# A graph layer with residual and layer norm: four buffers in place of two for the further edge windows, and branches ahead of the waits

**Profile.** The page is one execution under the profiler, slowest core; times in us unless marked ns, Lnnn a source line. Parts: engine busy times, 40 slices in busy tenths (PEclk is TensorE's granted clock), DMA queues, the critical chain, the costliest instruction groups (busy, mean ns, idle before and its releaser), DMA issues.

```text
span 2645.0 us, 62600 instructions
## 1 busy us (share of the span) xinstructions
PE 2525.4 (95%) x11786; PEld 2085.6 (79%) x11787; DVE 1446.5 (55%) x2972; ACT 1560.9 (59%) x2649; POOL 573.7 (22%) x994
## 2 busy tenths in 40 slices
PE   4588889999999999999999999999999999999997
PEld 3576678888888888888888888888888888888886
DVE  4344455656556555555555555555555555555554
ACT  2234456666666666666666666666666666666664
POOL 3222122222222222221121121112112111211211
PEclk6788899999999999999999999999999999999999
DMA  4344335454545445344434434444443444344342
GB/s 126 95 131 134 123 135 186 132 186 135 183 134 176 160 147 178 129 153 167 144 137 167 158 132 154 167 144 138 163 161 133 150 167 150 134 160 167 132 146 74
DMA packets 187084, 389.06 MB, mean 147 GB/s; under 512 B 54392, under 2 KB 54392, under 8 KB 174496
## 3 DMA queue, kind: packets, MB, share of 16 engines
q1 hardware_dynamic: 111888, 209.23, 22.9%
q0 software_dynamic: 23600, 77.12, 10.3%
q10 hardware_dynamic: 51568, 102.41, 10.3%
HBM read 286.53 MB, written 102.86 MB: 147 GB/s over the span
## 4 chain that ended last, share of the span: by engine, by line
PE 93%; DMA 2%; DVEq 1%; issue 1%; DVE 1%; ACT 1%; SPq 0%; ACTq 0%; POOLq 0%; POOL 0%
PE ps_g L787 83%; PE ps_hT L787 10%; DMA side_odd_gath<-in_x,side_odd_rec 1%; DVEq L236 1%; DMA side_odd_rec<-by_dst 1%; DVE side_odd_lo L667 0%; ACT side_odd_hi L453 0%; DMA following<-in_edges 0%; ACTq L236 0%; PE ps_g L768 0%; SPq L236 0%; ACT ps_g L483 0%; SPq L330 0%; DVE side_odd_local L660 0%; PE ps_g L778 0%
## 5 line engine op out<-in xcount | busy, mean ns | idle before, releaser
L787 PE MATMUL ps_g<-w_hi,hid_hi 128*128 128x512 f32 x1564 | 625.1, 400 | 0.0
L787 PE MATMUL ps_g<-hT_hi,w_hi 128*128 128x512 f32 x1568 | 620.3, 396 | 1.4 <-DVE hT_lo L681 1.4
L787 PE MATMUL ps_g<-w_hi,hid_lo 128*128 128x512 f32 x1564 | 620.7, 397 | 0.0
L787 PE MATMUL ps_g<-hT_hi,w_lo 128*128 128x512 f32 x1568 | 620.7, 396 | 0.0
L787 PE MATMUL ps_g<-hT_lo,w_hi 128*128 128x512 f32 x1568 | 619.7, 395 | 0.0
L787 PE MATMUL ps_g<-w_lo,hid_hi 128*128 128x512 f32 x1564 | 618.6, 396 | 0.0
L482 ACT ACTIVATE hid_hi<-ps_g,b_col 128x512 fp32r<-128x512 f32 x392 | 269.4, 687 | 488.8 <-PE ps_g L787 488.7
L687 DVE TENSOR_TENSOR hid_lo<-ps_g,hid_hi 128x512 fp32r<-128x512 f32 x392 | 269.9, 689 | 443.4 <-ACT ps_g L483 443.4
L472 ACT CAST hT_hi<-ps_hT 128x512 fp32r<-128x512 f32 x392 | 210.6, 589 | 328.1 <-PE ps_hT L787 312.4
L697 DVE SCALAR_TENSOR_TENSOR rows<-ps_g,rows 128x512 f32 (+1 forms) x391 | 269.7, 690 | 233.7 <-PE ps_g L787 198.3
L681 DVE TENSOR_TENSOR hT_lo<-ps_hT,hT_hi 128x512 fp32r<-128x512 f32 x392 | 252.6, 686 | 261.0 <-ACT hT_hi L472 261.0
(11 more groups left out here) (84 smaller groups left out, 2176.4 us busy)
## 6 DMA issues: line engine op xcount, KB each, us to landing
xT_in<-in_xT SPq DMA_DIRECT2D x98, 1024.0 KB, 7.3
rows<-in_x SPq DMA_DIRECT2D x97, 1024.0 KB, 5.4
out<-rows ACTq DMA_DIRECT2D x97, 1024.0 KB, 4.7
side_base_rec<-by_dst SPq DMA_DIRECT2D x196, 1.0 KB, 1.7
side_base_gath<-in_x,side_base_rec POOLq DMA_INDIRECT x196, 3.5
rows<-in_W SPq DMA_DIRECT2D x2, 1024.0 KB, 9.1
side_even_rec<-by_dst SPq DMA_DIRECT2D x77, 1.0 KB, 1.7
side_even_gath<-in_x,side_even_rec POOLq DMA_INDIRECT x77, 5.6
```

Of the source, the lines that this page charges most:

```text
L787: return nc.tensor.matmul(out_, a, b, start=start, stop=stop, skip_group_check=True)
```

**Timings so far.**

| | before |
|---|---|
| median of three runs | 2647.22 us |
| the profiled execution's own time | 2646.83 us |
| its span in the trace | 2645.0 us |
| TensorE (PE) busy | 2525.4 us, 95% |
| DVE busy | 1446.5 us, 55% |
| ACT busy | 1560.9 us, 59% |
| GpSimd (POOL) busy | 573.7 us, 22% |
| chain that ended last | PE 93% |
| mean granted TensorE clock | 0.972 |

**Task.**

```python
agg = jax.ops.segment_sum(x[src], dst, num_segments=N_NODES)
h = x + agg
h = jax.nn.relu(h @ W1 + b1)
h = h @ W2 + b2
return layernorm(x + jax.nn.relu(h), axis=-1)

src = jax.random.randint(..., (25000,), 0, 50000, jnp.int32)
dst = jnp.minimum((50000 * jax.random.uniform(..., (25000,)) ** 2.0).astype(jnp.int32), 49999)
```

**Change tried.** Each half group has four buffers for further windows, `more0` to `more3`, in place of `even` and `odd`. `first_further` now handles up to four further windows in nested branches, and it is called where the one was handled before; `rest_further` handles only the windows from the fifth on. The number of further windows of each half group is read once per group, at the head of each engine's group body. The table of uses has four parts in place of three, and the number of further windows is kept in a row of its own. On TensorE the further windows of a half group come ahead of its base window, and the branch on them ahead of the waits. On GpSimd both base windows are gathered ahead of the further ones.

```diff
@@ -20,6 +20,8 @@
 ROUND_SHIFT = PER_WINDOW.bit_length() - 1
 RING = 4
 XT_RING = 2
+MORE = 4
+MORE_SHIFT = MORE.bit_length() - 1
 NO_NODE = 65536.0
 EPS = 1e-5
 NORM_STEPS = 2
...
@@ -65,8 +67,9 @@
 
 
     def __init__(self, name, D, sb, sem):
-        self.base, self.even, self.odd = (Slot(f"{name}_{kind}", D, sb, sem) for kind in ("base", "even", "odd"))
-        self.slots = (self.base, self.even, self.odd)
+        self.base = Slot(f"{name}_base", D, sb, sem)
+        self.more = [Slot(f"{name}_more{i}", D, sb, sem) for i in range(MORE)]
+        self.slots = (self.base, *self.more)
 
 
 def gnn_layer(nc, x, xT, edges, W1, b1, W2, b2, consts, edge_no, in_piece, out):
...
@@ -230,38 +234,39 @@
             eng.wait_ge(semaphore, value)
             eng.sem_inc(passed, 1)
 
-        def table(eng, kind, s, g):
-
-            at = (kind * UNITS + s) * P
-            return eng.value_load(uses_row[0:1, bass.ds(g + at, 1)], min_val=0, max_val=1 << 20)
-
-        def even_uses(eng, s, g):
-            return table(eng, 0, s, g), table(eng, 0, s, g + 1)
-
-        def odd_uses(eng, s, g):
-            return table(eng, 1, s, g), table(eng, 1, s, g + 1)
+        def uses_so_far(eng, i, s, g):
+
+            return eng.value_load(uses_row[0:1, bass.ds(g + (i * UNITS + s) * P, 1)], min_val=0, max_val=1 << 20)
 
         def if_unsorted(eng):
 
             eng.wait_ge(order_known, 1)
             return eng.If(eng.value_load(unsorted[0:1, 0:1], min_val=0, max_val=n_sort) > 0)
 
-        def first_further(eng, s, g, work):
-
-            c0, c1 = even_uses(eng, s, g)
-            with eng.If(c1 > c0):
-                work(sides[s].even, c0, 1)
-
-        def rest_further(eng, s, g, work):
-
-            f0, f1 = odd_uses(eng, s, g)
-            with eng.If(f1 > f0):
-                lead = table(eng, 2, s, g) + 1
-                c1 = table(eng, 0, s, g + 1)
-                with eng.Fori(f0, f1) as f:
-                    work(sides[s].odd, f, (f - f0) * 2 + 2)
-                    with eng.If(c1 > f + lead):
-                        work(sides[s].even, f + lead, (f - f0) * 2 + 3)
+        def further_windows(eng, g):
+
+            return [eng.value_load(n_further[0:1, bass.ds(g + s * P, 1)], min_val=0, max_val=1 << 20)
+                    for s in range(UNITS)]
+
+        def first_further(eng, s, g, n, work, i=0):
+
+            with eng.If(n[s] > i):
+                work(sides[s].more[i], uses_so_far(eng, i, s, g), i + 1)
+                if i + 1 < MORE:
+                    first_further(eng, s, g, n, work, i + 1)
+
+        def rest_further(eng, s, g, n, work):
+
+            with eng.If(n[s] > MORE):
+                used = [uses_so_far(eng, i, s, g) for i in range(MORE)]
+                turns = uses_so_far(eng, 0, s, g + 1) - used[0]
+                with eng.Fori(1, turns) as turn:
+                    for i in range(MORE):
+                        if i == 0:
+                            work(sides[s].more[0], turn + used[0], turn * MORE + 1)
+                        else:
+                            with eng.If(n[s] > turn * MORE + i):
+                                work(sides[s].more[i], turn + used[i], turn * MORE + i + 1)
 
         block = ctx.enter_context(nc.Block())
 
...
@@ -336,10 +341,11 @@
                     load_window(s, g)(sides[s].base, g, 0)
                 if isinstance(g, int) and g == 0:
                     sp.wait_ge(table_ready, 2)
+                n = further_windows(sp, g)
                 for s in range(UNITS):
-                    first_further(sp, s, g, load_window(s, g))
+                    first_further(sp, s, g, n, load_window(s, g))
                 for s in range(UNITS):
-                    rest_further(sp, s, g, load_window(s, g))
+                    rest_further(sp, s, g, n, load_window(s, g))
 
             load_xT(0)
             sp.wait_ge(table_ready, 1)
...
@@ -419,13 +425,15 @@
                 nc.gpsimd.tensor_scalar(shift[0:r, 0:n], t, -1.0, 0.0, ALU.mult, ALU.add).then_inc(norm_ready, 1)
 
             def gather_group(g, factors=True):
+                n = further_windows(pool, g)
                 for s in range(UNITS):
                     gather(sides[s].base, g)
-                    first_further(pool, s, g, gather)
+                for s in range(UNITS):
+                    first_further(pool, s, g, n, gather)
                 if factors:
                     norm_factors(g - 2, FULL)
                 for s in range(UNITS):
-                    rest_further(pool, s, g, gather)
+                    rest_further(pool, s, g, n, gather)
 
             gather_group(0, factors=False)
             gather_group(1, factors=False)
...
@@ -506,25 +514,27 @@
                 act.dma_start(out[bass.ds(g * TILES * P, r * n), :].rearrange("(j p) d -> p j d", p=r),
                               rows[0:r, bass.ds((g % RING) * TILES, n), :]).then_inc(stored, 16)
 
-            def first_windows(s, g):
+            def first_windows(s, g, n):
                 split_hi(sides[s].base, g)
-                first_further(act, s, g, split_hi)
+                first_further(act, s, g, n, split_hi)
 
             def body(g, shape, then, after, first_group=False):
+                if then:
+                    n = further_windows(act, g + 1)
                 hidden(g, shape, 0)
                 if not first_group:
                     seed_g2(g, 2)
                 if then:
-                    first_windows(0, g + 1)
+                    first_windows(0, g + 1, n)
                 hidden(g, shape, 1)
                 if not first_group:
                     seed_g2(g, 0)
                 if then:
-                    first_windows(1, g + 1)
+                    first_windows(1, g + 1, n)
                 hidden(g, shape, 2)
                 hidden(g, shape, 3)
                 if then:
-                    rest_further(act, 0, g + 1, split_hi)
+                    rest_further(act, 0, g + 1, n, split_hi)
                     drain_hT(0, g + 1)
                     seed_hT(1, g + 1)
                 if not first_group:
...
@@ -635,17 +646,22 @@
             U = UNITS * P
             step(nc.vector.scalar_tensor_tensor(n_gran[:, :], ps_g1[0][0:1, U:2 * U], float(PER_WINDOW - 1),
                                                 start_row[0:1, :], ALU.add, ALU.subtract))
-            nc.vector.tensor_scalar(further[:, 0:U], n_gran[:, :], float(PER_WINDOW), None, ALU.max)
-            step(nc.vector.tensor_scalar(further[:, U:2 * U], n_gran[:, :], float(PER_WINDOW), float(-PER_WINDOW),
+            step(nc.vector.tensor_scalar(further[:, :], n_gran[:, :], float(PER_WINDOW), float(-PER_WINDOW),
                                          ALU.max, ALU.add))
-            step(nc.vector.tensor_scalar(uses[:, :], further[:, :], ROUND_SHIFT + 1, None, ALU.arith_shift_right))
+            for i in range(MORE):
+                last = nc.vector.tensor_scalar(uses[:, i * U:(i + 1) * U], further[:, :],
+                                               float(PER_WINDOW * (MORE - 1 - i)), None, ALU.add)
+            step(last)
+            step(nc.vector.tensor_scalar(uses[:, :], uses[:, :], ROUND_SHIFT + MORE_SHIFT, None,
+                                         ALU.arith_shift_right))
             nc.vector.tensor_copy(uses_f[:, :], uses[:, :]).then_inc(counted, 1)
+            nc.vector.tensor_scalar(n_further[:, :], further[:, :], ROUND_SHIFT, None, ALU.arith_shift_right)
             dve.wait_ge(turned, 1)
-            nc.vector.tensor_copy(uses_col[:, :], ps_g2[0][:, 0:2 * UNITS]).then_inc(turned_read, 1)
+            nc.vector.tensor_copy(uses_col[:, :], ps_g2[0][:, 0:MORE * UNITS]).then_inc(turned_read, 1)
             dve.wait_ge(rowed, 1)
-            step(nc.vector.tensor_copy(uses_row[0:1, 0:2 * U], ps_g2[1][0:1, :]))
-            nc.vector.tensor_tensor(uses_row[0:1, 2 * U:3 * U], uses_row[0:1, 0:U], uses_row[0:1, U:2 * U],
-                                    ALU.subtract).then_inc(table_ready, 1)
+            for i in range(2):
+                last = nc.vector.tensor_copy(uses_row[0:1, i * D:(i + 1) * D], ps_g2[1 + i][0:1, :])
+            last.then_inc(table_ready, 1)
 
             dve.wait_ge(w_hi_ready, 2)
             for i in range(2):
...
@@ -669,9 +685,9 @@
 
                 return work
 
-            def first_windows(s, g):
+            def first_windows(s, g, n):
                 place(s, g)(sides[s].base, g)
-                first_further(dve, s, g, place(s, g))
+                first_further(dve, s, g, n, place(s, g))
 
             def drain_hT(s, g):
 
...
@@ -717,16 +733,18 @@
                                                 ALU.add).then_inc(norm_step, 1)
 
             def body(g, shape, then, after, first_group=False):
+                if then:
+                    n = further_windows(dve, g + 1)
                 hidden(g, shape, 0)
                 if then:
-                    first_windows(0, g + 1)
+                    first_windows(0, g + 1, n)
```

(75 more changed lines are left out.)

**Predicted.** TensorE was taken to bound the kernel, leaving gains only before 400 us. From 2647 us, 24 for group 0, 47 for later stalls and 30 for the clock came off, 10 of costs went on: 2556 us, range 2538 to 2588.

**Effect.** Change in run time: -3.1%.

The changed kernel takes 2564.31 us (median of four runs, 2562.99 to 2565.53), the kernel before 2647.47 us in the same comparison. The ratio is 0.9687, with a 95% interval from 0.9673 to 0.9701: 83.2 us faster.

What follows compares the result with a forecast made beforehand.

Steps and rivals of the forecast that it cites:

- TensorE bounds the kernel: From 400 us on TensorE has no gap and the full granted clock, so the change can only win before that.
- The later stalls: Waits of TensorE for an odd window's low part after group 0's first product: 13 with 47 us, nearly all go.
- The clock: Granted TensorE clock lost around the later stalls: near 2.9 us each, taken as 2.3 for each of 13, 30 us gained.
- Group 0: Start of the kernel: with four windows in flight the first product moves from 107.97 to near 84 us, gaining 24 us.
- The larger tables: Setup ahead of group 0: setting up the larger tables costs about 2.5 us more.
- a round of four: In group 0, four windows take about as long as two, 7.0 us: 13 windows in about 26 us instead of 45.
- a wait of 7.0 us: In group 0, the other half group goes without its 7.04 us wait.
- crowded DVE: Densest groups: DVE places up to five windows, near 1.4 us each, between hidden products; second products wait, costing 6 us.
- the clock's start: Cost set against the gains: 4 us for the slow start of TensorE's clock.
- The way to slower: Branches and table loads ahead of half groups open 1.1 us TensorE gaps, 216 us in all, about 2760 us; slower 0.03.
- Four buffers: Half groups with up to four further windows are prepared beforehand, between hidden products; only group 0's two need more.

**Why the prediction was right, and which terms were off.**

The change made the kernel 83.2 us faster (2647.5 to 2564.3 us), where 2556 us was predicted, from 2538 to 2588. The main cause: a half group's edges come in windows of 128, and where it has two or more beyond its base window, TensorE no longer waits for the low part of the second one, because ACT and DVE now prepare that window between the hidden tiles and not after the last of them. Behind the first product of group 0 its idle time fell from 46.9 to 4.7 us, and its busy time for the same 11,588 matmuls from 2476.2 to 2454.8 us, mostly since its clock no longer falls around each stall. That is 63.6 us; the other 19.4 us come from group 0.

Two runs divide the 63.6 us. With the windows prepared late again, on ACT and DVE alone, the kernel took 2600.5 us, 36.2 us more. With the reads of the table put back at these windows as well it took 2633.5 us, another 33.0 us, and the stretch behind the first product was as long as in the kernel before (2527.6 against 2523.1 us). Behind the first product the two steps are 33.6 and 34.5 us; together they are 4.5 us more than the 63.6 us, as the stalls came back a little longer than they had been (51.1 us of idle time against 46.9). So the late preparation cost what it did by two things in a row: the place of the work behind the last hidden tile, and 2.4 to 2.5 us in which DVE read four table values into registers and branched before its first operation. What each would be worth alone depends on the other: a window prepared early should be off TensorE's path even with the four reads in front of it, but that was not run.

Point by point:

- *TensorE bounds the kernel, and only the part before 400 us can win.* Right. From 120 us to the last matmul the changed kernel has no gap at all, and from 375 us on both run at a granted clock of 1.00.
- *The later stalls: 13 with 47 us, nearly all go.* Right in the main: all 13 went, one new stall came, and the idle time fell by 42.2 us. The new one, 4.67 us, is at the fifth further window of group 1, the one half group behind group 0 with more than four. The prediction had named only the two half groups of group 0 as needing more than four buffers. That window's gather was issued at 98.03 us and ACT could split it only at 106.06 us, 8.0 us later, against a median of 3.6 us; a load of 1 MB had been issued at 97.68 us. That this load delayed it wasn't tested.
- *The clock: 2.3 us for each of 13 stalls, 30 us.* The mechanism was right and the size too large: the busy time fell by 21.4 us, about 1.8 us for each of the 12 stalls by which the two kernels differ. The term was read off as the share of clock missing over a whole stretch of 25 us, but the clock is partly missing while TensorE stands still, and there it costs nothing that the stall does not cost already. In the kernel before, one stall and the matmuls behind it:

```profile
250.30:254.50 4.20, 0.00 (x0) 0.00 (x1) 1.64 (x4) 0.62 (x1) 2.13 (x3) 0.88 0.35 80
254.50:260.30 5.80, 5.77 (x20) 5.12 (x21) 1.29 (x2) 2.39 (x5) 2.84 (x3) 0.50 0.59 169
```

From 108 to 375 us the granted clocks (0.79, 0.89 and 0.90 over 32, 60 and 175 us) add up to 30.8 us missing, close to the 30 us predicted; of these 5.8 us lie inside the 13 stalls, and the changed kernel still misses 3.5 us itself (0.89 from 88.6 to 120 us). That leaves 21.5 us. Behind the stall shown, matmuls of 512 columns start 0.43 us apart, at the level of 1.2 GHz, until 260.2 us, and then 0.233 us apart, at the level of 2.4 GHz. The stalls of the second half groups between 140 and 240 us were shorter (2.84 to 3.28 us); the clock was 1.00 through them, the first four matmuls behind them took 0.71 us instead of 1.20, and only about 1 us later it fell. The Trainium skill, in "TensorE: Matmul & The Clock Gate", Part 1, has two levels only, 1.2 and 2.4 GHz, which these spacings fit to within a tenth.

- *Group 0: first product near 84 us, a gain of 24 us.* It starts at 88.59 us, a gain of 19.4 us. Two steps of this term failed. The larger tables were put at 2.5 us; the matmuls behind the finished table start at 26.54 us instead of 21.16 us, 5.4 us later, since the small matmuls that turn the tables, twice as many, take 7.1 us instead of 2.9 us and start 1.0 us later. And the 13 further windows of the first half group were to take 26 us instead of 45, with a round of four as quick as a round of two. They took 33 us, from 39.0 to 72.2 us, because between the first four and the next four TensorE waited 10.7 us: those stood behind the first four windows of the other half group on SyncE, GpSimd, ACT and DVE. Taking one half group after the other in group 0 removed this gap and put two of 5.4 and 5.5 us into the second half group; that kernel took 2566.5 us. So the order was not what bounds group 0, and what bounds it stays open. That the term missed by only 4.6 us is in part luck: behind the first half group only a wait of 7.0 us had been counted as gained, and there the way to the first product fell from 30.1 us (77.9 to 107.97) to 16.4 us (72.2 to 88.59), 13.7 us.
- *Against it, 6 us for crowded DVE and 4 us for the clock's start.* Neither appeared. In no group does TensorE wait for a hidden tile's low part at the second products; a further window takes DVE about 1.1 us in group 1 of the changed kernel, where 1.4 us was assumed. And the granted clock was 0.99 already from 80 to 100 us, where the first products start.
- *The way to slower, branches and reads ahead of each half group opening gaps on TensorE.* It did not come about: behind the first product the changed kernel's TensorE has no idle time of kind "issue". And with TensorE's old order, waits first and branches inside, the kernel took 2563.4 us, the same. But the mechanism exists on the other engines. The kernel before with eight table reads for ACT and DVE at the head of every group, four of them moved there and four of them new in most groups, took 2831.3 us, 185 us more. The changed kernel has two reads there.
- *Four buffers.* Two buffers, both prepared early, took 2594.7 us, 51.5 us less than the kernel before, so most of the gain needs no further buffers. The number of buffers matters in group 0 (21.0 us) and in groups 1 and 2 (8.9 us); from group 3 on no half group has more than two further windows.

The errors partly cancel: too much for group 0 and for the clock (24 + 30 against 19.4 + 21.4, 13 us), too much for stalls (47 against 42.2, 5 us), and 10 us of costs that never came. 91 us were predicted and 83 us measured.

**What to carry to other kernels.**

When one engine asks for a piece right behind a long stage, see what the preparing engines do between their last earlier task and that piece: here both the place of the work and the register reads in front of it counted, 36 and 33 us. A table read keeps its engine from issuing, so read few values, once, and not in front of work that another engine waits for: eight at the head of each group cost 185 us, while the kernel before reads eight values a group in several places, and TensorE shows no gap in its steady groups. And count a stall twice where it is long enough for the clock to fall: its idle time, and what the work behind it takes longer, here 42 and 21 us. The second part is read from the busy time of the same work in both kernels; the granted clock over a stretch with stalls in it gives too much.

**What the runs showed of the hardware.**

- **Reads into registers are slow, and an engine issues nothing meanwhile.** With four reads and one or two branches in front of its next operation DVE is idle for 2.40 to 2.47 us, seen as "issue"; with one read and one branch for 0.29 us. Eight reads at a group's head leave ACT and DVE without work for 5.5 to 6 us. The Trainium skill, in "DMA: Bandwidth & Descriptors", Latency and other measured facts, states a floor of about 600 ns for a `tensor_load`. That these reads are such loads is not shown by a trace; 2.40 us for four fits the figure, and 0.29 us for one fits it only if part of the read passes under the operation before it, which was not tested.
- **Shorter stalls cost less clock.** With 13 stalls of 1.4 to 2.8 us, 26.7 us of idle time (late preparation with the count in a register), TensorE's busy time from the first product on was 2466.4 us; with 13 stalls of 1.8 to 4.8 us, 51.1 us of idle time (the reads put back), 2476.5 us; with one stall, 2454.8 us.
- **TensorE passes its table reads unseen as long as the waits ahead of them are met.** In steady groups it reads registers and branches between matmuls, and shows no gap from 375 us to the last matmul, before and after the change. With the eight reads ahead on ACT and DVE in the kernel before, the low parts came late, and TensorE then showed 93 gaps of kind "issue", 87.0 us, in front of edge matmuls. That these are its own reads, run only after a wait that ended late, is inferred from the order of the code and wasn't tested.
